# A four-layer graph network on one core: other order of the input loads and step tables, node products with transposes and halved bank hand-over

**Profile.** How to read it: one execution, slowest core, us unless ns; L and a number is a source line. 1 busy time by engine, 2 the same in 40 slices (tenths; PEclk the granted TensorE clock), 3 DMA queues, 4 the chain that set the end, 5 groups by cost and what they waited for, 6 DMA issues and landing times.

```text
span 14128.6 us, 163232 instructions
## 1 busy us (share of the span) xinstructions
PE 6607.3 (47%) x40537; PEld 5667.4 (40%) x40538; DVE 6544.2 (46%) x13266; ACT 1956.4 (14%) x3267; POOL 8845.0 (63%) x8158
## 2 busy tenths in 40 slices
PE   4777777774655555688600000085333334333333
PEld 3777777774555555677600000074111112111112
DVE  4444444444566666799700000198443434444344
ACT  0111111110222222466400000000000001000000
POOL 0888888886577777300177777501777774777773
PEclk7666666665777777899855555597555556555556
DMA  4333333333344444333222222232111111111111
GB/s 92 18 18 18 18 18 18 18 18 50 108 125 126 126 126 126 113 98 99 64 51 54 54 55 54 54 97 73 39 39 39 39 39 35 39 39 39 39 39 28
DMA packets 851570, 827.51 MB, mean 59 GB/s; under 512 B 630205, under 2 KB 636579, under 8 KB 848948
## 3 DMA queue, kind: packets, MB, share of 16 engines
q0 software_dynamic: 450064, 387.16, 18.6%
q1 hardware_dynamic: 401470, 439.92, 9.9%
HBM read 571.32 MB, written 255.06 MB: 58 GB/s over the span
## 4 chain that ended last, share of the span: by engine, by line
POOL 52%; issue 22%; PE 11%; DMA 8%; DVE 5%; SPq 2%; DVEq 1%; POOLq 0%; ACT 0%; ACTq 0%
POOL tab L728 21%; POOL aux L702 10%; POOL lane_tab L685 10%; DMA lane_tab<-rows,idx 8%; POOL buf_b L702 6%; POOL acc_w L702 5%; PE ps L1077 3%; PE ps L1188 1%; PE ps L1124 1%; PE ps L1110 1%; PE ps L967 1%; DVE buf_b L1631 1%; PE ps L957 1%; POOL t_first_tab L713 1%; PE ps L1073 1%
## 5 line engine op out<-in xcount | busy, mean ns | idle before, releaser
L728 POOL DMA_INDIRECT tab<-gcn_tab,idx x3136 | 2982.7, 951 | 1808.3 <-issue 1806.7
L685 POOL DMA_INDIRECT lane_tab<-rows,idx x1664 | 2595.9, 1560 | 797.2 <-issue 796.0
L1089 PE MATMUL ps<-ident_b,zero_b 128*128 128x512 bf16 x1664 | 778.8, 623 | 2912.5 <-issue 1606.8
L1710 DVE TENSOR_REDUCE buf_d<-ps 128x512 f32<-128x1536 f32 x416 | 731.2, 1758 | 2299.4 <-PE ps L1093 2299.4
L702 POOL DMA_INDIRECT aux<-att_tab,idx x1568 | 1485.6, 947 | 477.8 <-issue 477.8
L1089 PEld LDWEIGHTS ps<-ident_b,zero_b 128*128 128x128 bf16 x1664 | 182.7, 128 | 3277.3 <-issue 1831.6
L702 POOL DMA_INDIRECT buf_b<-src_tab,idx x832 | 843.2, 1014 | 457.6 <-issue 253.5
L991 PE MATMUL ps<-ident,srcg 128*128 128x128 f32 x3328 | 706.7, 398 | 690.4 <-DVE srcg L1339 690.3
L702 POOL DMA_INDIRECT acc_w<-src_tab,idx x832 | 815.1, 980 | 253.6 <-issue 249.9
L991 PEld LDWEIGHTS ps<-ident,srcg 128*128 128x128 f32 x3328 | 654.0, 301 | 737.2 <-DVE srcg L1339 737.2
L1167 PE MATMUL ps<-ident,acc_w 128*128 128x128 f32 x13 | 3.0, 423 | 1953.6 <-ACT idx L816 1953.6
(11 more groups left out here) (296 smaller groups left out, 14373.1 us busy)
## 6 DMA issues: line engine op xcount, KB each, us to landing
y_stash<-buf_c SPq DMA_DIRECT2D x208, 512.0 KB
tab<-y_stash SPq DMA_DIRECT2D x208, 512.0 KB, 3.3
aux<-in_edge_attr_dram SPq DMA_DIRECT2D x1696, 32.0 KB
h_stash<-aux SPq DMA_DIRECT2D x196, 264.0 KB, 2.1
tab<-gcn_tab,idx POOLq DMA_INDIRECT x3136
buf_c<-h_stash SPq DMA_DIRECT2D x156, 264.0 KB, 2.7
lane_tab<-rows,idx POOLq DMA_INDIRECT x1664, 3.2
aux<-att_tab,idx POOLq DMA_INDIRECT x1568
```

The costliest lines, as they stand in the source:

```text
L685: pool.indirect_dma_start(lane_tab[k][:, :], bass.IndirectOffsetOnAxis(ap=idx[:, b, u:u + 1], axis=0), rows[:, b, u, 0:D1], None, compute_ ...
L728: pool.indirect_dma_start(g_rows[k][:, u, :], None, table[:, :], bass.IndirectOffsetOnAxis(ap=idx[:, k % RING, u:u + 1], axis=0)).then_inc ...
L1089: pe.matmul(ps[:, 4 * (q % 2) + c, :].rearrange("p (k f) -> p k f", f=P), zero_b[:, :], bc(ident_b[:, :].unsqueeze(1), [P, 4, P]), start=T ...
L1710: dve.tensor_reduce(g_sum[b], parts(4 * b), AX.X, ALU.add).then_inc(s.split_joined, 1)
```

**Old kernel.**

| | us |
|---|---|
| median of three runs | 14130.92 |
| lowest, highest | 14119.66, 14131.49 |
| the profiled execution's own time | 14130.73 |
| its span | 14128.6 |
| busy: GpSimd, TensorE, VectorE, ScalarE | 8845.0, 6607.3, 6544.2, 1956.4 |
| setup, to the first node transposes | 0 to 262.07 |
| node product stages (windows looked at) | 262 to 313, 3523 to 3634, 6985 to 7100, 11881 to 11940, 14015 to 14074 |
| granted TensorE clock in these windows (1.0 is full) | 0.94, 0.75, 0.69, 0.88, 0.88 |
| GpSimd busy in the third of them | 75.44 of 115 |

**Task.**

```python
x = ln(x + L0(x))   # gate = sigmoid(ea16 @ W_edge + b); mean over src of gate * (x @ W_node.T + b)[dst]
x = ln(x + L1(x))   # z = [x[dst], x[src], ea64]; batchnorm over the edges;
                    # x + segment_sum(sigmoid(bn(z @ Wf.T + bf)) * softplus(bn(z @ Wc.T + bc)), dst)
x = ln(x + L2(x))   # h = x @ W; attention softmax over the edges of each dst; elu(sum of att * h[src])
x = ln(x + L3(x))   # two GCN convolutions: relu(conv(x, W1, b1)), then conv(., W2, b2)
```

**Change tried.** Loads: the two small gate inputs count on the semaphore of the first six edge blocks; the later edge blocks are issued ahead of the biases; `x` is issued by ScalarE's queue, once the first edge blocks have landed; GpSimd issues the zeros once edge blocks 6 to 8 have landed. Order: the matmuls that spread the tile columns go ahead of the weight transposes, and VectorE makes the places between gate blocks 5 and 6. Select chunks alternate between two sets of `sel` slots and PSUM banks. Node transposes use `pe.transpose`. In the source table stage (two windows to a bank, one set of banks) the banks of windows 0 to 3 and 4 to 6 have semaphores of their own.

```diff
-            sp.dma_start(we_bc[:, :], ...).then_inc(s.weights_loaded, 16)
-            sp.dma_start(be_c[:, :], ...).then_inc(s.weights_loaded, 16)
+            sp.dma_start(we_bc[:, :], ...).then_inc(s.ea_loaded0, 16)
+            sp.dma_start(be_c[:, :], ...).then_inc(s.ea_loaded0, 16)
...
             sp.dma_start(w12[:, 1, :], w2).then_inc(s.weights_loaded, 16)
+            for half in range(2):
+                sp.wait_ge(s.ea_clean, half + 1)
+                for b in range(3):
+                    load_ea(6 + 3 * half + b, 3 * half + b, (s.ea_loaded1, s.ea_loaded2)[half])
+            sp.wait_ge(s.ea_clean, 3)
+            load_ea(12, 0, s.ea_loaded3)
             (nine bias and batchnorm loads)
-            sp.wait_ge(s.x_clean, 1)
-            sp.dma_start(x_n[:, 0:FULL_W, :], ...).then_inc(s.x_loaded, 16)
-            sp.dma_start(x_n[0:TAIL_N, FULL_W, :], ...).then_inc(s.x_loaded, 16)
-            for half in range(2):
-                (the same edge loads, here)
...
             pool.wait_ge(s.zeros_made, 1)
+            pool.wait_ge(s.ea_loaded1, 16 * 3)
             (zeros to the four lanes and to t_first_tab)
...
-            act.wait_ge(s.weights_loaded, 16 * 9)
+            act.wait_ge(s.x_clean, 1)
+            act.wait_ge(s.ea_loaded0, 16 * 8)
+            act.dma_start(x_n[:, 0:FULL_W, :], ...).then_inc(s.x_loaded, 16)
+            act.dma_start(x_n[0:TAIL_N, FULL_W, :], ...).then_inc(s.x_loaded, 16)
             act.wait_ge(s.gate_lin, 1)
             act.activation(gate_t, gate_t, ACT.Sigmoid, bias=be_c[:, 0:1]).then_inc(s.gate_done, 1)
...
+            pe.wait_ge(s.tile_cols, 1)
+            for b in range(SB):
+                last = pe.matmul(region(b, P), bc(t_col[:, b:b + 1], [P, P]), ident[:, :], start=True, stop=True)
+            last.then_inc(s.tile_rows, 1)
+
-            pe.wait_ge(s.weights_loaded, 16 * 9)
+            pe.wait_ge(s.weights_loaded, 16 * 7)
             (weight transposes; the tile_rows matmuls stood behind these and wt_copied)
...
             for c in range(CHUNKS_S):
                 blocks = blocks_of(c)
                 pe.wait_ge(s.selected, c + 1)
+                if c >= 2:
+                    pe.wait_ge(s.steps_made, c - 1)
                 for k, t in enumerate((src_f, dst_f, gate_t)):
                     for n, b in enumerate(blocks):
-                        last = pe.matmul(ps[:, k, 0:CH], t[:, b, :], sel[:, n, :], ...)
+                        last = pe.matmul(ps[:, 4 * (c % 2) + k, 0:CH], t[:, b, :], sel[:, 6 * (c % 2) + n, :], ...)
...
                 def transposes(c, k):
                     pe.wait_ge(s.node_xs, c + (base + 1))
+                    pe.sem_inc(s.passed, 1)
                     for w in range(WPC):
-                        last = pe.matmul(region(8 * k + w, P)[0:D, :], xs[k][:, w, :], ident[:, :], start=True, stop=True)
+                        last = pe.transpose(region(8 * k + w, P)[0:D, :], xs[k][:, w, :], ident[:, :])
...
-                    pe.wait_ge(s.node_evacuated, c + (base + (1 if per_bank == 4 else 2)))
+                    if per_bank == 4:
+                        pe.wait_ge(s.node_evacuated, c + (base + 1))
+                    else:
+                        pe.wait_ge(s.half_evacuated, c * 2 + 1)
                     for w in range(WPC):
+                        if per_bank == 2 and w == 4:
+                            last.then_inc(s.half_products, 1)
+                            pe.wait_ge(s.half_evacuated, c * 2 + 2)
...
-            dve.wait_ge(s.weights_loaded, 16 * 9)
-            dve.wait_ge(s.ea_loaded0, 16 * 6)
+            dve.wait_ge(s.ea_loaded0, 16 * 8)
             (gate blocks 0 to 5)
+            dve.wait_ge(s.tile_rows, 1)
+            (t_row, w_row and the places, moved here from behind the last gate block)
             (gate blocks 6 to 12)
+            select(0)
             for c in range(CHUNKS_S):
+                if c + 1 < CHUNKS_S:
+                    select(c + 1)
                 dve.wait_ge(s.select_done, c + 2)
                 (three evictions, now from banks 4 * (c % 2) and on)
...
             def to_src_tab(c, k):
                 dve.wait_ge(s.stage_free, c + 1)
+                dve.wait_ge(s.half_products, c + 1)
                 for k0 in range(0, WPC, 2):
+                    if k0 == 4:
+                        last.then_inc(s.half_evacuated, 1)
+                        dve.wait_ge(s.node_products, c + (CHUNKS + 3))
```

More of the change, by code:

```diff
@@ L266, in build @@
             "node_evacuated",
+            "half_products",
+            "half_evacuated",
             "stage_full",
@@ L479, in _ @@
                              arr[FULL_T * P:E].rearrange("(a e) -> a e", a=1)).then_inc(s.tiles_loaded, 16)
-            sp.dma_start(we_bc[:, :], w_edge.rearrange("k a -> (a k)").partition_broadcast(P)).then_inc(s.weights_loaded, 16)
-            sp.dma_start(be_c[:, :], b_edge.partition_broadcast(P)).then_inc(s.weights_loaded, 16)
+            sp.dma_start(we_bc[:, :], w_edge.rearrange("k a -> (a k)").partition_broadcast(P)).then_inc(s.ea_loaded0, 16)
+            sp.dma_start(be_c[:, :], b_edge.partition_broadcast(P)).then_inc(s.ea_loaded0, 16)
             def load_ea(b, slot, done):
@@ L510, in _ @@
                 sp.dma_start(bn_col[half * D:half * D + D, 2 + k // 2:3 + k // 2], gam.rearrange("(d a) -> d a", a=1)).then_inc(s.bias_loaded, 16)
-            sp.wait_ge(s.x_clean, 1)
-            sp.dma_start(x_n[:, 0:FULL_W, :], x[0:FULL_W * P, :].rearrange("(w p) f -> p w f", p=P)).then_inc(s.x_loaded, 16)
-            sp.dma_start(x_n[0:TAIL_N, FULL_W, :], x[FULL_W * P:N, :]).then_inc(s.x_loaded, 16)
-            for half in range(2):
[L515 to L519, removed]
             sp.wait_ge(s.lanes_done, 1)
@@ L741, in _ @@
         def _(act):
-            act.wait_ge(s.weights_loaded, 16 * 9)
+            act.wait_ge(s.x_clean, 1)
+            act.wait_ge(s.ea_loaded0, 16 * 8)
+            act.dma_start(x_n[:, 0:FULL_W, :], x[0:FULL_W * P, :].rearrange("(w p) f -> p w f", p=P)).then_inc(s.x_loaded, 16)
+            act.dma_start(x_n[0:TAIL_N, FULL_W, :], x[FULL_W * P:N, :]).then_inc(s.x_loaded, 16)
             act.wait_ge(s.gate_lin, 1)
@@ L929, in _ @@
             pe.wait_ge(s.wt_copied, 6)
[L930 to L933, removed]
             pe.wait_ge(s.places_made, 1)
@@ L939, in _ @@
                 pe.wait_ge(s.selected, c + 1)
+                if c >= 2:
+                    pe.wait_ge(s.steps_made, c - 1)
                 for k, t in enumerate((src_f, dst_f, gate_t)):
                     for n, b in enumerate(blocks):
-                        last = pe.matmul(ps[:, k, 0:CH], t[:, b, :], sel[:, n, :], start=(n == 0), stop=(n == len(blocks) - 1))
+                        last = pe.matmul(ps[:, 4 * (c % 2) + k, 0:CH], t[:, b, :], sel[:, 6 * (c % 2) + n, :], start=(n == 0), stop=(n == len(blocks) - 1))
                 last.then_inc(s.select_done, 1)
@@ L1260, in _ @@
                     dve.sem_inc(s.ea_clean, 1)
[L1261 to L1271, removed]
             dve.wait_ge(s.tile_rows, 1)
-            trow_ps = ps[:, 4:8, :].rearrange("p a b -> p (a b)")[:, 0:S]
+            trow_ps = ps[:, 0:4, :].rearrange("p a b -> p (a b)")[:, 0:S]
             link(dve.tensor_copy(t_row, trow_ps))
@@ L1289, in _, with select @@
             link(dve.tensor_copy(in_group[:, :, 0:1], t_grp[:, :, 0:1]))
+            dve.wait_ge(s.ea_loaded1, 16 * 3)
+            for b in range(3):
+                gate_block(6 + b, b)
+            link(dve.memset(x_flat[:, 0:EB], 0.0))
+            dve.sem_inc(s.ea_clean, 1)
+            dve.wait_ge(s.ea_loaded2, 16 * 3)
+            for b in range(3, 6):
+                gate_block(6 + b, b)
+            dve.wait_ge(s.ea_loaded3, 16 * 2)
+            gate_block(12, 0)
+            dve.sem_inc(s.gate_lin, 1)
             dve.sem_inc(s.places_made, 1)
             dve.sem_inc(s.select_done, 1)
+            def select(c):
+                for n, b in enumerate(blocks_of(c)):
+                    last = dve.tensor_scalar(sel[:, 6 * (c % 2) + n, :], t_row[:, c * CH:(c + 1) * CH], ids[:, b:b + 1], None, ALU.is_equal)
+                last.then_inc(s.selected, 1)
+            select(0)
             for c in range(CHUNKS_S):
                 at = slice(c * CH, (c + 1) * CH)
-                for n, b in enumerate(blocks_of(c)):
-                    last = dve.tensor_scalar(sel[:, n, :], t_row[:, at], ids[:, b:b + 1], None, ALU.is_equal)
-                last.then_inc(s.selected, 1)
+                bank = 4 * (c % 2)
+                if c + 1 < CHUNKS_S:
+                    select(c + 1)
                 dve.wait_ge(s.select_done, c + 2)
-                dve.tensor_copy(src_s[:, at], ps[:, 0, 0:CH])
-                dve.scalar_tensor_tensor(dst_s[:, at], w_row[:, at], -float(P), ps[:, 1, 0:CH], ALU.mult, ALU.add)
-                dve.tensor_copy(gate_s[:, at], ps[:, 2, 0:CH]).then_inc(s.steps_made, 1)
+                dve.tensor_copy(src_s[:, at], ps[:, bank, 0:CH])
```

(15 more changed lines are left out.)

**Outcome.** Run time stayed within half a per cent, down by 0.46%.

The changed kernel takes 14,060.71 us (median of 15 runs, 14,004.23 to 14,114.89) against 14,131.25 us (15 runs, 14,118.31 to 14,138.69): a ratio of 0.9954, 95% interval 0.9944 to 0.9964. That is 70.5 us faster, where 122 us were forecast, and it lies outside the forecast range. The spread is a result too: 20 us before, 111 us after. The experiments were timed in two sets, each with the kernel before timed again: its medians were 14,123.71 us (13 runs, beside the first four experiments) and 14,135.19 us (7 runs, beside the last two), and gains are taken against the median of the same set.

A forecast was written before the change was run, and what follows sets the result against it. The setup's serial chain (first 262 us) and the five node product stages were taken to lie on the path: 57 + 10 + 36 + 17 + 2 = 122 us, so 14,009 from 14,131 us, 8 times in 10 between 13,988 and 14,042.

The forecast's parts named there:

- stages 0, 3 and 4 are bound by TensorE: 12 us each, 36: Node product stages 0, 3, 4: cheaper transposes save 0.86 us in each of 14 chunks, 12 us a stage, 36 together.
- The setup, forecast at 57 + 10 us: Setup: VectorE's waits go, 24.8 + 26.7 + 5.5, about 57 us; selection and eviction hidden in three select chunks, 10 us.
- The reason given for the second: Setup: VectorE's 26.72 us wait for the second edge loads goes because step tables fill the time in which they land.
- The source table stage, forecast at 17 us: Source table stage: banks handed over in halves, TensorE binds at about 4.5 us a chunk instead of 6.00, 17 us in all.
- The third stage waits for GpSimd's scatters: 2 us: Third node product stage (attention): bound by waiting for GpSimd's scatters, so it gains only 2 us.
- The way to the other side: Delayed zeros collide with loads, 60 us; TensorE at 1.2 GHz in most node stages, 70 us; about 14,140 us; slower: 0.01.
- The collision: Setup: delayed zeros collide with x and the last edge blocks, which land 60 us later.
- The clock half: Node stages: a TensorE with shorter bursts is granted 1.2 GHz for most of them, costing another 70 us.

The follow-up runs named there:

- the first four experiments: Changed kernel with plain matmuls: 14,019.93 us; kernel before with only the transposes: 14,153.81; changed kernel with four plain matmuls a chunk: 14,047.83; with transposes doubled: 14,021.76.
- the last two: Changed kernel with first chunk's transposes tripled, later ones single: 13,988.52 us; changed kernel with first chunk's transposes left out, later ones doubled: 14,020.59 us.

**Why the prediction was wrong.**

The forecast was 122 us; measured were 70.5 in the medians and 75.1 between the two profiles. The kernel has five node product stages, numbered 0 to 4 (layer 0, the source table of layer 1, attention, and the two GCN convolutions); in each, 14 chunks are transposed and multiplied on TensorE.

**The step that failed: "stages 0, 3 and 4 are bound by TensorE: 12 us each, 36".** It took the cost of one transpose at full clock (0.126 us against 0.249 for a plain matmul) and the 0.94 to 0.95 clock that these stages had before, and assumed that the second survives the first. It did not. In the profiled execution the three stages ran at 0.54, 0.50 and 0.50, that is at 1.2 GHz for nearly all of their length, and took 63.0, 67.0 and 67.0 us instead of 49.1, 50.0 and 49.8: 48.1 us lost instead of 36 gained, 84 us off. This is the main cause of the miss; that the kernel became faster all the same is the work of the setup (81.4 us less) and of the source table stage (41.7 less). The loss of the clock is shown by exchange: with plain matmuls put back and all the rest of the change kept, the kernel took 14,019.93 us against 14,123.71 for the kernel before in the same set, and the three stages were at 0.95 or more; with only the transposes put into the kernel before, it took 14,153.81. That transposes are no gain here is thus not because one of them is dearer: where such a stage happened to run at full clock it took 37.7 us, the 12 us less that the prediction computed.

**What lost the clock.** Not a gap: TensorE was busy for 66.98 of the 67.00 us. Not the transpose as a kind: four plain matmuls a chunk, as long busy as seven transposes, also left two of these three stages at half clock, and with all transposes made twice the three were at 0.95 or more and the kernel took 14,021.76 us (these two are one run each). It is a matter of two things together. Stages 1 to 4 begin behind 10.89 to 142.78 us without TensorE work, and their opening transposes took 3.17 us, the length at half clock. Before, the opening was two chunks of plain matmuls (6.20 us in the first GCN convolution), and the first product behind it already took its full-clock length, 1.77 us. With half that opening the first product was at half clock in stages 2, 3 and 4 (3.25 us), and from there chunks with seven transposes did not bring the clock up, while chunks with fourteen did within one chunk. Stage 1 opened the same way, but its first product, which is longer (3.31 us), was at full clock, and the stage stayed there. Stage 0 is the other half of it: it began at full clock (its first product took 1.77 us), lost it in the next chunk (2.64 us, then 3.25), and stayed at half. With the opening made longer again (28 transposes in a row) and all later chunks light, stages 0, 3 and 4 took 39.5, 40.0 and 40.6 us and the kernel 13,988.52 us: that is 146.7 us less than the kernel before in the same set, against 70.5 for the changed kernel, so 76 us more, for some 2.5 us of useless work a stage (5.67 instead of 3.17 us of opening transposes). Why a short opening sometimes suffices is open: with the transposes alone in the kernel before, the first GCN convolution opened with 14 of them too, yet ran at full clock.

The Trainium skill, on the page "TensorE: Matmul & The Clock Gate" in the section "Part 4: PE-mode transpose", says that a transpose "doesn't count as PE-busy the same way" and that full clock does not engage for it. By that rule stages 3 and 4 would have stayed at half clock in the run with the transposes doubled as well, as their other work is that of the changed kernel. The runs here differ: the clock rose from 0.50 to 1.00 at the end of a row of 28 transposes with nothing between them, and stages with doubled transposes held 0.95. The measurement decides.

**The spread.** In the profiles of kernels with light chunks, each of stages 0, 3 and 4 is at one of the two clocks for most of its length, and which one differs from stage to stage; so the runs most likely differ in it too, and the median is that of a mixture. The profile shows 14,056 us with the stages of layer 0 and of both convolutions at half clock and the source table at full. Five of the 15 runs lie between 14,105 and 14,115 us. A source table stage at half clock would give that: a product there takes 6.32 instead of 3.29 us at half clock and its transposes 1.70 instead of 0.95, so 14 × 3.8 = 53 us more, 14,109. No profile of the changed kernel caught one of those runs, so this stays an estimate.

**The setup, forecast at 57 + 10 us.** The idle times went as forecast, but the sum was too small: 81.4 us. All three idle times of VectorE went (24.77 for weights, 26.72 for edge loads, 10.65 for tile rows), and nothing came in their place. The reason given for the second, that the step tables fill the time of the loads, was not needed: edge blocks 6 to 8 had landed at 77.38 us, before VectorE was done with block 5 at 80.92. The missing 14 us are, in the main, these. The gate began 27.9 us earlier and not 24.8: without the zeros that GpSimd had issued from 5.53 us on, three small VectorE instructions took 0.17, 0.28 and 0.23 us instead of 1.34, 1.61 and 1.77, and the matmuls that spread the edges' keys, on which the gate's start depends, began 2.06 us earlier and took 4.68 instead of 5.88 us. From the last gate block to the first select matmul 8.8 us went and not 5.5, beside the tables that moved (24.79 us before, 3.75 after, of which 12.26 were the tables). And the select phase, the four chunks of one-hot matmuls, fell from 61.5 to 43.1 us, 18.4 and not 10: 10.6 are the three gaps of 3.53 us that TensorE no longer has, and 7.8 are the same matmuls at 0.93 of full clock instead of 0.81.

**The source table stage, forecast at 17 us.** This was to come from handing its banks to VectorE in halves and from cheaper transposes. Right in mechanism, mis-sized: 41.7 us in the profile. A product and its transposes now follow each other in 4.1 us where 4.5 was forecast, and the clock, which the prediction took as low as before (0.77), was 0.97 with TensorE busy for 58.89 of 59.3 us instead of 89.69 of 101. With plain transposes and all the rest of the change this stage takes 70.5 us, also at 0.97, so 30.5 us belong to the halved banks and the clock that came with them, and 11.2 to the transposes.

**"The third stage waits for GpSimd's scatters: 2 us".** The 2 us did not come. TensorE's own part of this stage ran at half clock too (67.1 instead of 62.0 us), and from its start to that of the next stage the kernel took 3.0 us longer; other stretches made up for it, so that this stage, the loops and the norms together changed by 0.1 us.

**The way to the other side** was named in the prediction as zeros colliding with the loads, and a TensorE with shorter bursts at 1.2 GHz for 70 us. The collision never came: no gate block waited for a load. The clock half did come, and cost 84 us against the forecast. It was treated as a condition of a far case, with one chance in a hundred that the kernel ends slower, and given no weight in the sum, although the profile before showed a lowered clock in one of these stages, the source table with its waits (0.75). What softened it was the setup (14 us more than forecast) and the source table (25 more): 122 − 84 + 14 + 25 − 2 = 75 us. That the total is off by only 47 us between the profiles is luck: two terms that were too small hid part of the one with the wrong sign.

**What to carry to other kernels.**

Before a TensorE instruction is made cheaper, ask what clock its stage is granted and what holds it there; a stage bound by TensorE can lose more by 1.2 GHz than the cheaper form saves. Look at the opening of each stage: some 2.5 us of repeated transposes at the start of each were worth 76 us to the whole kernel here. A spread that grows from 20 to 111 us can mean that something in the kernel has two states; then read the clock stage by stage before averaging.

Look at what stands ahead of an urgent load. With the later edge loads ahead of `x`, the zeros later, the tables between two gate blocks and their matmuls ahead of the weights', 62 us of idle time went and none came back. No run takes these parts one by one. The trace says only that the moved tables were not needed for edge blocks 6 to 8, and that the last weight load was issued at 17.01 us and took some 13 us to land, against 30.30 and 50.5 before, so that the gate at 52.96 us would not have waited for it under its old semaphore either.

**What the runs showed of the hardware.**

- The granted clock depended on what went before. Identical chunks ran for 34 us at 1.00 in one kernel and for 63 us at 0.50 in another, with TensorE busy throughout in both. The Trainium skill, on the page "TensorE: Matmul & The Clock Gate" in the section "Part 1: The HAM clock gate (the "warmup" mystery)", says that the default state is throttled and activity releases it; the trace agrees in so far as each rise shown here came behind continuous work, but a TensorE that was busy for 66.98 of 67.00 us was not released.
- Seven float32 transposes took 0.95 us at full clock against 1.74 us for seven plain matmuls, with one record each instead of two, and 1.70 us at half clock.
- Which property of the light chunks leaves them at half clock stays open. Both the share of weight loads and the amount of array work differ between chunks with seven and fourteen transposes, and no run separates these.
- Issuing the load of `x` (3.2 MB in rows of 256 bytes) from ScalarE's queue, with no zeros under way, kept the queue for 13.92 us where SyncE's queue was held 55.13 us before; order and contention changed together, so the two are not told apart.
- Small VectorE instructions were slower while GpSimd issued the zeros (5.53 to 11.59 us): 1.34, 1.61 and 1.77 us against 0.17, 0.28 and 0.23 with the zeros issued later. The two profiles with early zeros (the kernel before, and that with only the transposes exchanged) show the long times, the six with late zeros the short ones. A copy behind the first of them took 0.23 us in both cases.
